# Low parts of four gate weights computed on GpSimd in a two-layer graph kernel

**Profile.** The page is one execution under the profiler, slowest core; times in us unless marked ns, Lnnn a source line. Parts: engine busy times, 40 slices in busy tenths (PEclk is TensorE's granted clock), DMA queues, the critical chain, the costliest instruction groups (busy, mean ns, idle before and its releaser), DMA issues.

```text
span 364.1 us, 4603 instructions; the slowest of 8 cores (360.6 to 364.1 us)
## 1 busy us (share of the span) xinstructions
PE 329.7 (91%) x1605; PEld 260.8 (72%) x1605; DVE 277.4 (76%) x525; ACT 153.8 (42%) x259; POOL 36.9 (10%) x61
## 2 busy tenths in 40 slices
PE   1999959999788989899979999998999989989992
PEld 0366859988666867568756876896888768768882
DVE  0536487969987988899899686877677787796875
ACT  0377865342338133572568336443323424312111
POOL 1132020000102001300000000000000000000442
PEclk9999997899999999999999999998999999999997
DMA  7999960000174806209577213003213312001110
GB/s 165 291 307 285 355 231 31 0 2 0 29 151 86 167 1 121 54 0 221 157 229 186 77 43 88 15 24 102 78 43 88 87 43 60 29 29 31 54 36 29
DMA packets 17572, 36.64 MB, mean 101 GB/s; under 512 B 2506, under 2 KB 8139, under 8 KB 17548
## 3 DMA queue, kind: packets, MB, share of 16 engines
q1 hardware_dynamic: 15816, 30.75, 28.5%
q0 software_dynamic: 1296, 5.51, 8.0%
q10 hardware_dynamic: 436, 0.08, 0.1%
HBM read 26.89 MB, written 4.19 MB: 85 GB/s over the span
## 4 chain that ended last, share of the span: by engine, by line
PE 52%; DVE 27%; issue 9%; ACT 7%; DMA 2%; POOL 1%; POOLq 0%; DVEq 0%; SPq 0%; ACTq 0%
PE f_pY L85 32%; PE f_pT L85 6%; PE f_pH L85 4%; DVE Alo L1624 3%; PE f_pY L1003 3%; DVE Dlo L727 3%; PE f_pY L1023 3%; ACT Dhi L511 2%; DVE wlo L755 2%; DMA w<-in_l_w 2%; ACT E L1481 2%; PE f_pY L1013 1%; DVE rz L1646 1%; DVE Dt L774 1%; PE f_pT L956 1%
## 5 line engine op out<-in xcount | busy, mean ns | idle before, releaser
L85 PE MATMUL f_pY<-Dhi,whi 128*128 128x512 f32 (+2 forms) x152 | 60.9, 401 | 5.6 <-DVE wlo L755 4.6
L85 PE MATMUL f_pY<-Dlo,whi 128*128 128x512 f32 (+2 forms) x152 | 59.8, 394 | 0.0
L85 PE MATMUL f_pY<-Dhi,wlo 128*128 128x512 f32 (+2 forms) x152 | 59.6, 392 | 0.0
L85 PEld LDWEIGHTS f_pY<-Dhi,whi 128*128 128x128 f32 x152 | 29.7, 195 | 13.6 <-DVE wlo L755 6.2
L1618 DVE TENSOR_TENSOR E<-E,adj 128x512 f32<-128x512 f32 x32 | 22.0, 688 | 21.1 <-ACT E L1481 21.1
L85 PEld LDWEIGHTS f_pY<-Dhi,wlo 128*128 128x128 f32 x152 | 29.7, 195 | 6.3
L85 PEld LDWEIGHTS f_pY<-Dlo,whi 128*128 128x128 f32 x152 | 29.7, 195 | 6.0 <-issue 0.2
L1517 ACT ACTIVATE th<-rz 128x512 f32<-128x512 f32 x16 | 10.1, 633 | 52.1 <-DVE rz L1646 52.1
L511 ACT CAST Dhi<-Dt 128x1036 fp32r<-128x1036 f32 x14 | 14.1, 1055 | 41.4 <-DVE Dt L777 14.3
L85 PE MATMUL f_pY<-Ahi,msgh 128*128 128x512 f32 x64 | 26.3, 411 | 4.8 <-DVE Alo L1624 4.8
L85 PE MATMUL f_pY<-Ahi,msgl 128*128 128x512 f32 x64 | 25.6, 400 | 0.0
(11 more groups left out here) (228 smaller groups left out, 802.3 us busy)
## 6 DMA issues: line engine op xcount, KB each, us to landing
adj<-in_adjT SPq DMA_DIRECT2D x32, 256.0 KB, 3.5
w<-in_l_w SPq DMA_DIRECT2D x10, 512.0 KB, 12.7
even<-in_conv_w SPq DMA_DIRECT2D x3, 768.0 KB, 20.3
odd<-in_conv_w SPq DMA_DIRECT2D x3, 768.0 KB, 22.6
y<-xlo POOLq DMA_DIRECT2D x4, 512.0 KB, 6.5
n_x<-x_scratch SPq DMA_DIRECT2D x16, 128.0 KB, 2.9
out<-outt SPq DMA_DIRECT2D x16, 128.0 KB, 1.9
even<-even POOLq DMA_DIRECT2D x2, 768.0 KB, 5.9
```

The costliest lines, as they stand in the source:

```text
L85: last = nc.tensor.matmul(out, a, b, start=start and k == 0, stop=stop and k == len(steps) - 1)
```

**Timings so far.**

- three runs, median (lowest to highest): 373.09 us (366.51 to 373.10)
- profiled execution: its time / span of the slowest core: 365.85 us / 364.1 us
- spans of the 8 cores: 360.6 to 364.1 us
- PE (TensorE) busy: 329.7 us, 91%
- DVE (VectorE) busy: 277.4 us, 76%
- ACT (ScalarE) busy: 153.8 us, 42%
- POOL (GpSimd) busy: 36.9 us, 10%
- chain that ended last: PE 52%, DVE 27%, issue 9%, ACT 7%, DMA 2%

**Task.**

```python
h = relu(bn1(conv1(x^T)));  h = bn2(conv2(h))          # 17 taps
x_conv = relu(h + x^T)^T
s = x @ w_se.T + b_se                                  # 3 columns
A = exp(-dist(s, s)) * adj
msg = relu(x @ w_msg.T + b_msg);  x_nmp = A @ msg
gi = concat(x_conv, x_nmp) @ w_ih.T + b_ih             # 768 columns: r, z, n
gh = x @ w_hh.T + b_hh
r = sigmoid(gi_r + gh_r);  z = sigmoid(gi_z + gh_z);  n = tanh(gi_n + r * gh_n)
x = layernorm(x + (1 - z) * n + z * x)
```

**Modification.** The subtractions of the slabs 5 to 8 of the list of weights (w_hh 0 and 1, w_ih 2 and 3) are taken out of VectorE's steps 1, 2, 4 and 5 and put at the head of GpSimd's late program, ahead of the transfer that sums the gate biases. They count on a semaphore of their own; the first gate tile on TensorE waits for both counts, and ScalarE's copy of the first gathered half waits for GpSimd's count. The high parts stay on ScalarE in the same steps.

```diff
+    wog = m.sem("n_weights_lo_by_gpsimd")
...
+    BY_V = NM + DC
...
+        def weights_low(n):
+
+            _s, place, hi, lo = WTS[n]
+            pool.wait_ge(wh, n + 1)
+            nc.gpsimd.tensor_tensor(lo, place, hi.bitcast(F32), ALU.subtract).then_inc(wog, 1)
+
         def late():
+            for n in range(BY_V, NW):
+                weights_low(n)
             pool.wait_ge(gb, 32)
             pool.dma_start(gate_b[:, 0:2 * D], t["b_hh"][:, 0:2 * D], accum_op=ALU.add).then_inc(bs, 16)
...
         def hi_n(b, h):
 
             act.wait_ge(av, 16 * b + 8 * h + 8)
+            if first(b) and h == 0:
+                act.wait_ge(wog, NW - BY_V)
...
                 if first(b) and n == 7:
                     v.wait_ge(bs, 16)
-                if first(b) and n in GATE_AT:
-                    weights_low(GATE_AT[n])
...
             if first(g_b) and g_k == 0:
-                pe.wait_ge(wo, NW)
+                pe.wait_ge(wo, BY_V)
+                pe.wait_ge(wog, NW - BY_V)
```

**Forecast.** VectorE was taken to set the pace in the first half batch, TensorE behind it; 2.2 us gained, eaten by the wait for late gate biases, left about +0.5 us on 373.09: 373.6 us, range 366.0 to 376.0.

**After the run.** New time over old: 1.0188, so slower.

The changed kernel took 373.02 us, median of five runs (371.99 to 382.40), and the kernel before, run beside it on the same chip, 366.51 us. Two of the five runs of the kernel before (373.09 and 373.10 us) and one of the changed kernel (382.40 us) were in a slower state of the chip, and the ratio of the others is 1.0188 with a 95% interval of [1.0142, 1.0233]: slower, by about 6.9 us of 366.5 (0.0188 times 366.5), though whether by more than 2% is not settled. The other runs of the kernel before took 366.1 to 366.5 us, and that, not the earlier median of 373.09 us, is the base that counts.

A forecast was written before the change was run, and what follows sets the result against it.

The forecast's parts named there:

- Four subtractions leave VectorE and return 2.2 us: First half batch, 185 to 197 us: two early subtractions return some 1.7 us, two late perhaps 0.5; TensorE about 2.2 us earlier.
- GpSimd takes them up: GpSimd does the four subtractions taken from VectorE, about 10.8 us in all, then issues the gate-bias transfer.
- The sum: At the first gate tile: 2.2 us gained, eaten by the bias wait; 1.3 us later, about +0.5 us after absorption by TensorE.
- 2.7 us for each subtraction: GpSimd's time per moved subtraction, estimated as three times the columns of a 128x256 product of 0.895 us; 10.8 us for four.
- GpSimd ends near 196 us: End of GpSimd's four subtractions, counted from the first high part at 185.1 us plus 10.8 us; the bias transfer issues then.
- VectorE waits for the late gate biases, which eats the gain, about +0.5 us: VectorE's step 7, ahead of mlo: biases land near 201.3 us, so the stretch ends near 202.6 instead of 200.9.
- Its own step from 1.3 us to 0.5: First gate tile ends near 204.0 instead of 202.65 us, 1.3 us later; TensorE's waiting work absorbs part, leaving about +0.5 us.
- 373.6 us: Forecast time of the whole changed kernel, from a median of 373.09 us with about +0.5 us.
- The chance of 0.02 for slower by over 2%: Whole kernel: chance 0.02 of slower by over 2%, beside 0.96 within 2% and 0.02 faster by over 2%.

**Why the prediction held in its range and missed in its reasons.**

**The cause of the result.** The four subtractions on GpSimd hold up VectorE: its instructions with two inputs in SBUF (the mask, and the low part Alo of each gathered block) don't get on until GpSimd's reading instruction ends, 0.68 us becoming 1.8 to 2.3. That, and TensorE's gaps of 2.71 us with the lower clock behind them, make the kernel 1.0188 times as long as before. With GpSimd writing for about as long (2.28 us a slab instead of 2.03) without reading, and the transfer of the gate biases issued between the second and the third slab, the kernel took 0.9951 times as long as before; with the subtractions in the same order it took 1.0183 times as long. The difference, 2.3% or 8.5 us of 366.3, is the price of the reads.

**"Four subtractions leave VectorE and return 2.2 us": right in kind, a little too much.** It was read from TensorE's gaps, 0.84 us early and 0.18 late, and from starts 0.87 us apart. The run without reads and without the late biases gained 1.8 us (0.0049 times 366.3), 1.4 to 1.6 of it between the first gather and step 9.

**"GpSimd takes them up", and nothing else changes: the step that failed.** The sum treated the two engines as independent; it had no term for what GpSimd's reads do to VectorE, and the reads measured 8.5 us, TensorE's gaps and its slower clock included. The trace of the kernel before had a small sign of it: near the end, VectorE's instruction on gn (both inputs in SBUF) takes 0.43 us with GpSimd idle (the first row) and 0.61 a tile later (the last), beside a GpSimd instruction that reads one tile (the second row):

```profile
334.28 0.43 DVE L1656 SCALAR_TENSOR_TENSOR gn<-th,gn 128x256 f32<-128x256 f32 x1
...
339.55 0.41 POOL L1317 TENSOR_SCALAR old<-th 128x256 f32<-128x256 f32 x1 [0.75 <-ACT th L1517]
...
339.61 0.61 DVE L1656 SCALAR_TENSOR_TENSOR gn<-th,gn 128x256 f32<-128x256 f32 x1
```

The Trainium skill says it outright, in "SBUF — State Buffer", section "Who interferes with whom": a VectorE instruction with two SBUF inputs contends with a GpSimd instruction that reads SBUF, and not with one that only writes. The same page's section "Summary: rules for kernel authors" adds that the second one to issue "fully blocks" until the first finishes. The traces here agree: 0.68 to 0.70 us beside writes, an end 0.55 us behind GpSimd's end beside reads of one or two tiles, 0.74 us unchanged for the instruction that has one input in PSUM. That was a way for the change to lose, and the prediction had neither a term nor a chance for it.

**"2.7 us for each subtraction": too long.** It was scaled by columns from a product of 0.895 us for 256 columns; measured were 4.06 us for two back to back and 1.83 to 1.86 alone. A part that doesn't grow with the columns, some 0.4 us by these two sizes (an estimate), had been multiplied by three. The guess that GpSimd ends near 196 us was nevertheless too early (199.6), because ScalarE's high parts for the second pair came late: GpSimd stood idle for 5.77 us before them, ScalarE had waited 4.82 us for TensorE's distances, and TensorE for VectorE. The sum took all four high parts as ready when the first was.

**"VectorE waits for the late gate biases, which eats the gain, about +0.5 us": such a wait exists, but it is not what slowed the changed kernel.** With GpSimd only writing and the transfer behind all four slabs, so that this cost stood alone, VectorE waited 3.37 us for the biases on the slowest core and the kernel took 1.0101 times as long as before, 3.7 us more. What the sum had too small or left out: a transfer that needed 5.8 us to land, not 5.2; a transfer issued at 197.3 us, not 196; and the clock, as behind a gap of 2.98 us TensorE ran at 1.2 GHz for the next 5.6 us. Its own step from 1.3 us to 0.5, for work of TensorE that absorbs the rest, had no row behind it. In the changed kernel itself this wait is not seen on the slowest core, and moving its transfer forward, with the subtractions kept, changed nothing that can be told (1.0183 times the kernel before, against 1.0188).

**The number.** 373.6 us was built on the early median of 373.09 with +0.5 us. The base was 366.5 us and the increase 6.9 us; that 373.6 lies so near to 373.02 is luck. The chance of 0.02 for slower by over 2% was too small for a result whose interval, 1.42 to 2.33%, includes 2%.

**What to carry to other kernels.**

Before an elementwise step is moved from VectorE to GpSimd, ask which VectorE instructions will run beside it: if they have two inputs in SBUF and are what TensorE waits for, the move can cost more than it frees (2.3% here, for a relief of 0.5%). Work of GpSimd that only writes, or falls beside VectorE's instructions with an input in PSUM, was free of that cost; cutting the reading work into three pieces shortened the single waits, but the kernel took as long as with whole subtractions (1.0187 times the kernel before), with the late biases in the way of a verdict on the pieces alone. And anything that stands behind the moved work in GpSimd's program, such as a transfer, has to be put where its reader doesn't wait: that alone was worth 1.5% once the reads were gone, from 1.0101 to 0.9951.

**What the runs showed of the hardware that was not expected.**

- A held-up VectorE instruction is shown as busy, not as waiting: 2.29 us for 0.68 us of work. The chain and the busy shares then name VectorE, and only the unusually long instruction tells that another engine is behind it. A mask or an Alo (128x512) that was held up ended 0.53 to 0.56 us behind the end of the GpSimd instruction in each case that was looked at, for a subtraction as for a copy.
- It goes both ways: in the run where both engines subtract, GpSimd's subtraction took 2.62 us instead of 1.85.
- TensorE's clock fell in this stage of the changed kernel: behind each of the two gaps of 2.71 us the granted clock was 0.51 and 0.50 over the next 3 us, products started 0.43 us apart instead of 0.23, and each gap cost about 1.4 us beyond its own length. In the run with the subtractions in pieces the gaps among the gathers were at most 1.23 us and the granted clock there was 1.00.
- The length of a gap did not settle the clock by itself. With the subtractions kept and only the bias transfer moved forward, four cores had the same gap of 2.71 or 2.72 us and a granted clock of 1.00 for the 6 us behind it; where both engines subtract, a gap of 3.34 us left it at 1.00 on two cores.
